# Zero-mean residual and block outputs in a four-layer, eight-block kernel: variances from sums of squares, scaling moved, a shorter angle prelude

### What is the reference?

```python
def _layernorm(x, eps=1e-05):
    m, v = mean(x, -1), var(x, -1)
    return (x - m) / sqrt(v + eps)

for block in (L0_attn, L0_ffn, L1_attn, L1_ffn, L2_attn, L2_ffn, L3_attn, L3_ffn):
    x = x + _layernorm(block(_layernorm(x)))
```

### What does the change do?

X is centred once on arrival, and every block output is made with zero mean: the output matrices (w_fc, the last Fourier matrix, W_out, wo2, w2f, wo3) and their biases are centred over the output channels in the kernel. A block output's variance is then the sum of its squares: one Square on ScalarE (scale 1/sqrt(128)) for four tiles and one reduce_sum on VectorE. VectorE adds the output to X by a fused multiply-add per tile, straight from PSUM; X's sum of squares comes from four Squares with accum_out on ScalarE; GpSimd makes two roots, each after an add of eps; VectorE scales X into XN without a shift. Biases come into PSUM by one bf16 matmul per group, with a matrix of 1/32 and the bias split into three bf16 parts. The RMS norm's scale of L1_attn is no longer applied to its output: SS, the mean square plus its eps, goes into the root as 1e-5 * SS ("later scaling"). The two blocks with a norm of their own keep bn_stats for it, and GpSimd adds the shift beta; in L1_ffn's and in the last tail the outputs' means are still taken. The two transpose banks alternate. In L1_attn's prelude the angle is held in turns, so that reduction takes one rounding and one subtraction, in two halves, cos comes from sin of a quarter turn less the angle's size, and the running sum over tiles is one scan. In L3_attn one multiplication moves to the end of VectorE's step and its sums have two buffers.

```diff
@@ helpers: the old ones (listed under the kernel before) go, these come
-def schedule(phases):
-def slot(phase, g):
-def statistics(c, v, tiles, sl, eps=1e-5):
-def tails(c, v, make, between=None, finish=None):
-def pool_tails(c, pool, phases, nv0, base, finish=False):
-def act_tails(c, act, phases, nv0, base, made=None, nt=None, bank=None):
...
+ROOT = D ** -0.5
+def rsqrt(c, pool, dst, src, eps):
+    if eps:
+        c.n_eps += 1
+        c.nc.gpsimd.tensor_scalar(dst, src, eps, None, ALU.add).then_inc(c.eps_added, 1)
+        pool.wait_ge(c.eps_added, c.n_eps)
+        src = dst
+    return c.nc.gpsimd.tensor_tensor(dst, src, c.MHALF[:, 0:GT], ALU.pow)
+def group(g):
+    return slice(GT * g, GT * g + GT)
+def square_y(c, act, g, y):
     nc = c.nc
+    if g >= 2:
+        act.wait_ge(c.v1_ready, c.n_y + g - 1)
+    nc.scalar.activation(c.SQ[:, g % 2, :, :], y, ACT.Square, scale=ROOT).then_inc(c.squared, 1)
+def sum_y(c, v, g, more=None):
+    nc = c.nc
+    v.wait_ge(c.squared, c.n_sq + g + 1)
+    ins = nc.vector.reduce_sum(c.V1[:, g, :], c.SQ[:, g % 2, :, :], axis=AX.X)
+    if more is not None:
+        c.dve.link(v, ins)
+        ins = nc.vector.scalar_tensor_tensor(c.V1[:, g, :], more[:, group(g)], 1e-5, c.V1[:, g, :], ALU.mult, ALU.add)
+    ins.then_inc(c.v1_ready, 1)
+def root_y(c, pool, g, eps=1e-5):
+    pool.wait_ge(c.v1_ready, c.n_y + g + 1)
+    rsqrt(c, pool, c.R1[:, g, :], c.V1[:, g, :], eps).then_inc(c.r1_ready, 1)
+def add_y(c, v, g, y):
+    v.wait_ge(c.r1_ready, c.n_y + g + 1)
     for j in range(GT):
...
+        last = c.nc.vector.scalar_tensor_tensor(c.X[:, GT * g + j, :], y[:, j, :], c.R1[:, g, j:j + 1],
+                                                c.X[:, GT * g + j, :], ALU.mult, ALU.add)
+    last.then_inc(c.x_added, 1)
+def square_x(c, act, g):
+    act.wait_ge(c.x_added, c.n_x + g + 1)
+    if c.n_x + g:
+        act.wait_ge(c.v2_ready, c.n_x + g)
     for j in range(GT):
...
+        last = c.nc.scalar.activation(c.SQX[:, j, :], c.X[:, GT * g + j, :], ACT.Square, scale=ROOT,
+                                      accum_out=c.V2[:, g, j:j + 1])
+    last.then_inc(c.v2_ready, 1)
+def root_x(c, pool, g):
+    pool.wait_ge(c.v2_ready, c.n_x + g + 1)
+    rsqrt(c, pool, c.R2[:, g, :], c.V2[:, g, :], 1e-5).then_inc(c.r2_ready, 1)
+def scale_x(c, v, g):
+    v.wait_ge(c.r2_ready, c.n_front + g + 1)
+    for j in range(GT):
+        t = GT * g + j
+        last = c.nc.vector.tensor_scalar(c.XN[:, t, :], c.X[:, t, :], c.R2[:, g, j:j + 1], None, ALU.mult)
+    last.then_inc(c.xs_ready, 1)
+def transpose_xn(c, pe, g):
+    n = c.n_front + g
+    bank = c.PS[6 + g % 2]
+    pe.wait_ge(c.xs_ready, n + 1)
+    if n >= 2:
+        pe.wait_ge(c.nt_ready, n - 1)
     for j in range(GT):
         last = c.nc.tensor.transpose(bank[:, P * j:P * j + P], c.XN[:, GT * g + j, :], c.w("ident"))
     last.then_inc(c.xs_transposed, 1)
+def copy_nt(c, act, g, nt):
+    act.wait_ge(c.xs_transposed, c.n_front + g + 1)
+    c.nc.scalar.activation(nt[:, GW * g:GW * g + GW], c.PS[6 + g % 2][:, :], ACT.Copy).then_inc(c.nt_ready, 1)
+def moments(c, v, g, y):
+    nc = c.nc
+    for j in range(GT):
+        last = nc.vector.bn_stats(c.ST[:, g, j, :], y[:, j, :])
+    c.dve.link(v, last)
+    for j in range(GT):
+        last = nc.vector.bn_aggr(c.MVO[:, g, j, :], c.ST[:, g, j, :])
+    return last
+def normalise(c, v, g, y, R):
+    for j in range(GT):
+        last = c.nc.vector.tensor_scalar(y[:, j, :], y[:, j, :], c.MVO[:, g, j, 0:1], R[:, g, j:j + 1],
+                                         ALU.subtract, ALU.mult)
+    c.dve.link(v, last)
+def root(c, pool, g, R):
+    return rsqrt(c, pool, R[:, g, :], c.MVO[:, g, :, 1], 1e-5)
...
@@ loads, VectorE and GpSimd
                 nc.gpsimd.memset(c.MHALF[:, :], -0.5).then_inc(const_ready, 1)
                 pool.wait_ge(const_ready, 1)
...
+                nc.gpsimd.memset(c.BONES[:, :], 1.0 / 32)
+                for g in range(G):
+                    pool.wait_ge(var_ready, g + 1)
+                    rsqrt(c, pool, c.R2[:, g, :], c.MV0[:, g, :, 1], 1e-5).then_inc(c.r2_ready, 1)
             @block.vector
             def _(v):
+                def centre(g):
+                    for j in range(GT):
+                        last = nc.vector.bn_stats(c.ST[:, g, j, :], c.X[:, GT * g + j, :])
+                    c.dve.link(v, last)
+                    for j in range(GT):
+                        last = nc.vector.bn_aggr(c.MV0[:, g, j, :], c.ST[:, g, j, :])
+                    last.then_inc(var_ready, 1)
+                    v.wait_ge(var_ready, g + 1)
+                    for j in range(GT):
+                        t = GT * g + j
+                        last = nc.vector.tensor_scalar(c.X[:, t, :], c.X[:, t, :], c.MV0[:, g, j, 0:1], None,
+                                                       ALU.subtract)
+                    c.dve.link(v, last)
                 for g in range(G):
                     v.wait_ge(x_loaded[g], 16)
...
+                    centre(g)
+                    scale_x(c, v, g)
+        c.n_front = G
...
@@ l0_attn
+                for g in range(G):
+                    act.wait_ge(h_ready, g + 1)
+                    if g >= 2:
+                        act.wait_ge(c.v1_ready, g - 1)
+                    for j in range(GT):
+                        last = nc.scalar.activation(c.SQ[:, g % 2, j, :], Y[:, GT * g + j, :], ACT.Square, scale=ROOT,
+                                                    accum_out=c.V1[:, g, j:j + 1])
+                    last.then_inc(c.v1_ready, 1)
+                for s in range(G + 1):
+                    if s < G:
+                        square_x(c, act, s)
+                    if s:
+                        copy_nt(c, act, s - 1, c.NT[1])
             @block.gpsimd
             def _(pool):
...
+                pool.wait_ge(centred, 1)
+                for g in range(G):
+                    nc.gpsimd.tensor_tensor(c.XN[:, group(g), :], c.XN[:, group(g), :], rep(w("bfc"), GT), ALU.add)\
+                        .then_inc(xb_ready, 1)
+                for g in range(G):
+                    root_y(c, pool, g)
+                for s in range(G + 2):
+                    if s < G:
+                        pool.wait_ge(c.own_scaled, s + 1)
+                        nc.gpsimd.tensor_tensor(Y[:, group(s), :], Y[:, group(s), :], rep(w("bet0"), GT), ALU.add)\
+                            .then_inc(c.own_ready, 1)
+                    if 0 <= s - 1 < G:
+                        pool.wait_ge(c.own_var, s)
+                        root(c, pool, s - 1, c.R1).then_inc(c.own_root, 1)
+                    if s >= 2:
+                        root_x(c, pool, s - 2)
             @block.vector
             def _(v):
+                two = w("wfc", 0, 2 * D).rearrange("p (k d) -> p k d", k=2)
+                dve.link(v, nc.vector.reduce_sum(c.MEANS[:, 0:2], two, axis=AX.X))
+                nc.vector.scalar_tensor_tensor(two, c.MEANS[:, 0:2].unsqueeze(2).to_broadcast([P, 2, D]), -1.0 / D, two,
+                                               ALU.mult, ALU.add).then_inc(centred, 1)
                 for b in range(B):
                     last = nc.vector.reduce_sum(NSUM[:, b:b + 1], c.NT[0][:, S * b:S * b + S], axis=AX.X)
                 last.then_inc(nsum_ready, 1)
@@ -393,22 +460,35 @@
                 dve.link(v, nc.vector.reduce_sum(L[:, :], LH[:, :, :], axis=AX.X))
                 dve.link(v, nc.vector.reciprocal(AS[:, :], L[:, :]))
                 dve.link(v, nc.vector.tensor_tensor(AS[:, :], AS[:, :], L[:, :], ALU.mult))
...
+                v.wait_ge(xb_ready, G)
+                for g in range(G):
                     for j in range(GT):
                         t = GT * g + j
...
+                        last = nc.vector.scalar_tensor_tensor(Y[:, t, :], FB[:, g // 2, :], AS[:, t:t + 1], c.XN[:, t, :],
                                                               ALU.mult, ALU.add)
...
+                    last.then_inc(h_ready, 1)
+                for s in range(G + 3):
+                    if s < G:
+                        g = s
+                        v.wait_ge(c.r1_ready, g + 1)
+                        for j in range(GT):
+                            t = GT * g + j
+                            last = nc.vector.scalar_tensor_tensor(Y[:, t, :], Y[:, t, :], c.R1[:, g, j:j + 1], w("gam0"),
+                                                                  ALU.mult, ALU.mult)
+                        last.then_inc(c.own_scaled, 1)
+                    if 0 <= s - 1 < G:
+                        g = s - 1
+                        v.wait_ge(c.own_ready, g + 1)
+                        moments(c, v, g, Y[:, group(g), :]).then_inc(c.own_var, 1)
+                    if 0 <= s - 2 < G:
+                        g = s - 2
+                        v.wait_ge(c.own_root, g + 1)
+                        normalise(c, v, g, Y[:, group(g), :], c.R1)
```

(182 more changed lines are left out.)

266 lines of the change are left out of this document (104 added, 162 removed).

### What does the profiler show before the change?

One profiled execution on the slowest core, in us unless ns is written; L12 is line 12 of the kernel. 1 busy time (PEld: TensorE's weight loads), 2 busy tenths in 40 slices (PEclk: granted clock), 3 DMA queues, 4 the chain that ended last, 5 costly groups with the idle time before them and its releaser, 6 DMA issues. The chain is left out here.

```text
span 1330.2 us, 13838 instructions
## 1 busy us (share of the span) xinstructions
PE 905.9 (68%) x4198; PEld 690.5 (52%) x4198; DVE 858.1 (65%) x1840; ACT 632.5 (48%) x1249; POOL 697.2 (52%) x578
## 2 busy tenths in 40 slices
PE   3903438886459999992350583776525999999994
PEld 1303326765437766772120362666423777777773
DVE  2785368886648876988599435897555455544444
ACT  3744523332537767773410552110423666666664
POOL 1043325554429978993310226663222677777784
PEclk9955559999659998997585595998655999999997
DMA  4000000000010000000000000000010100000001
GB/s 155 1 0 1 0 0 1 1 1 1 23 41 1 1 1 1 1 1 1 0 0 0 1 1 0 1 1 0 0 48 0 49 24 13 16 22 25 1 1 32
DMA packets 8984, 15.45 MB, mean 12 GB/s; under 512 B 456, under 2 KB 6608, under 8 KB 8784
## 3 DMA queue, kind: packets, MB, share of 16 engines
q1 hardware_dynamic: 8624, 10.50, 2.5%
q10 hardware_dynamic: 288, 4.09, 0.7%
HBM read 13.53 MB, written 1.05 MB: 11 GB/s over the span
## 5 line engine op out<-in xcount | busy, mean ns | idle before, releaser
L207 POOL TENSOR_TENSOR RSTD<-VPE,MHALF 128x4 f32<-128x4 f32 x72 | 82.7, 1148 | 294.5 <-DVE VPE L161 294.5
L1777 POOL TENSOR_TENSOR x_GS<-x_GF,x_GS 128x512 fp32r<-128x512 f32 x128 | 173.4, 1361 | 86.0 <-ACT x_GS L1755 83.1
L1208 POOL TENSOR_TENSOR m_HS<-m_HF,m_HS 128x512 fp32r<-128x512 f32 x128 | 188.9, 1504 | 23.8 <-DVE m_HF L1219 23.0
L1714 PE MATMUL PS<-x_NS,x_WU 128*128 128x512 f32 x768 | 190.2, 403 | 0.0
L1714 PEld LDWEIGHTS PS<-x_NS,x_WU 128*128 128x128 f32 x768 | 146.2, 191 | 31.7 <-DVE x_GF L1793 2.3
L1793 DVE SCALAR_TENSOR_TENSOR x_GF<-PS,W,x_GE 128x512 f32<-128x512 f32 x128 | 95.5, 750 | 103.9 <-ACT x_GE L1747 103.9
L243 PE MATMUL PS<-W,XN 128*128 128x128 f32 x128 | 34.0, 420 | 182.9 <-ACT XN L228 92.8
L243 PEld LDWEIGHTS PS<-W,XN 128*128 128x128 f32 x128 | 22.4, 212 | 192.7 <-ACT XN L228 182.0
L1166 PE MATMUL PS<-m_NS,m_WU 128*128 128x512 f32 x384 | 115.3, 438 | 0.0
L1178 PE MATMUL PS<-m_HS,m_WD 128*128 128x512 f32 x384 | 99.7, 395 | 2.7 <-issue 2.7
L1464 PE MATMUL PS<-h_PV,W 128*128 128x128 f32 x512 | 69.8, 301 | 41.7 <-DVE h_PV L1533 41.7
(11 more groups left out here) (357 smaller groups left out, 1927.2 us busy)
## 6 DMA issues: line engine op xcount, KB each, us to landing
x_W<-in_l3w SPq DMA_DIRECT2D x8, 512.0 KB, 3.7
W<-in_pack ACTq DMA_DIRECT2D x1, 3415.5 KB
m_W<-in_l1w SPq DMA_DIRECT2D x2, 1024.0 KB, 7.8
x_W<-in_l3w SPq DMA_DIRECT2D x8, 256.0 KB, 4.1
X<-in_x SPq DMA_DIRECT2D x4, 256.0 KB, 13.8
out<-X SPq DMA_DIRECT2D x4, 256.0 KB, 2.3
W<-in_pack ACTq DMA_DIRECT2D x1, 576.0 KB, 4.7
W2S<-in_b2s SPq DMA_DIRECT2D x1, 8.0 KB
```

The lines of the kernel that those rows point to most:

```text
L207: c.nc.gpsimd.tensor_tensor(c.RSTD[:, sl, :], c.VPE[:, sl, :], c.MHALF[:, 0:GT], ALU.pow).then_inc(c.rstd_ready, 1)
L1208: nc.gpsimd.tensor_tensor(HS[i % 3][:, 1, k, :], HF[i % 3][:, k, :], HS[i % 3][:, 0, k, :].bitcast(F32), ALU.subtract).then_inc(low_ready, 1)
L1714: last = nc.tensor.matmul(PS[XB[q % 3] + half][:, :], WU[e % 2][:, a, F3 * half + P * k:F3 * half + P * k + P], NS[:, b, GW * g:GW * g + G ...
L1777: nc.gpsimd.tensor_tensor(GS[i % 2][:, 1, k, :], GF[p % 4][:, :], GS[i % 2][:, 0, k, :].bitcast(F32), ALU.subtract).then_inc(gl_ready, 1)
```

### How long did it take before?

| | |
|---|---|
| median of 3 runs | 1332.68 us (1332.55 to 1338.3) |
| profiled execution | 1331.95 us, span 1330.2 us, mean granted TensorE clock 0.828 of full speed |
| PE / DVE / ACT / POOL busy | 905.9 / 858.1 / 632.5 / 697.2 us (68 / 65 / 48 / 52% of the span) |
| L207 POOL, 1/sqrt | 72 x 1148 ns, idle before it 294.5 us, all until DVE L161 |
| L228 ACT, scale and shift in place | 482 ns each, four in 1.65 us |
| L243 PE, turning XN | 128 matmuls, 34.0 us busy, idle before them 182.9 us |

### What did the forecast say?

Tails and angle prelude were taken as engine chains wholly on the path, expert stages as TensorE-bound. Terms 37 + 14 + 3 + 12 + 3 - 2.5 = 66.5 us took 1332.7 to 1266 us; forecast 1268, range 1250 to 1292.

### Did it help?

Faster: a run takes 6.2% less time than it did.

The kernel after takes 1252.8 us (median of 4 runs, 1250.04 to 1253.85) where the kernel before took 1334.6 us in the same comparison: a ratio of 0.938, 95% interval 0.935 to 0.941. The profiled execution took 1252.24 us, its span is 1250.4 us, the mean granted clock 0.845 of full speed.

What follows compares the result with a forecast made beforehand.

Steps and rivals of the forecast that it cites:

- the engine that was to pace a tail: In the two-phase tails, ScalarE was forecast to set the pace at about 3.3 us per group.
- The tails are a round trip on the path: In the tails TensorE only turns tiles; time is a round trip VectorE, GpSimd, ScalarE, VectorE, wholly on the path.
- the expert stages stay as they are: The two expert stages, bound by TensorE, were forecast not to change.
- 37 us for five tails: Five two-phase tails: ScalarE at 3.3 us per group, 1.4 us less three times, latency 3 us less; 7.5 us per tail.
- 3 us less latency per tail: Two-phase tails: means, shift and one 1.65 us scaling go, a pow with an add of eps stays; about 3 us less.
- 3 us for L3_attn's reordering: In L3_attn, the changed order of operations was forecast to save perhaps 3 us.
- 14 us for the two three-phase tails: Three-phase tails: adds 5.9 us apart fall to about 4.2 us, with GpSimd's beta add; 7 us each, 14 us.
- 12 us for the prelude: Angle prelude: fused steps, clipping and cos steps go, halves overlap ScalarE's sines, a scan replaces adds; end about 12 us earlier.
- 3 us for the last tail: The last tail of the kernel was forecast to give 3 us.
- 2.5 us of cost: Losses: centring 1408 columns beside L0_ffn's matrices, 1.5 us, and a serial start, 1 us.
- The way to the other side: Squares over 1 us each make ScalarE pace seven tails over 6 us per group, ending about 1342 us; slower 0.02.

### Why was the prediction right, and where its terms were off?

The forecast was 1268 us, range 1250 to 1292, from a sum of 66.5 us. The kernel took 1252.8 us against 1334.6: 82 us less. Direction and range held, the range only just: its lower end was 2.8 us away, and the sum was 15 us short. That it came so close is partly luck, since the engine that was to pace a tail was the wrong one, two terms were too small by 8 and 10 us, and three others too favourable by 1 to 2 us each.

The main cause of the measured outcome is that in the five two-phase tails the residual adds of the four groups follow one another faster. These tails took 155.2 us before and 109.9 us after, 45.3 of the 80 us between the two traces, and 31.2 of the 45.3 lie between the first add and the last. Before, VectorE had 4.65 us of work per group without a gap, and TensorE's order made it wait besides; after, it has 2.7 us per group and waits for GpSimd. The rest, 8.6 and 5.5 us, is a shorter way to the first add and behind the last. From the traces, summed over the five tails, in us:

| kernel | to the first add | first to last add (mean distance) | from the last add | sum |
|---|---|---|---|---|
| before | 40.9 | 73.7 (4.91) | 40.6 | 155.2 |
| before, TensorE makes all products first | 40.9 | 62.6 (4.17) | 40.6 | 144.1 |
| after, but statistics and scaling as before, means back | 37.7 | 55.6 (3.70) | 38.6 | 131.9 |
| the same without the means | 34.1 | 47.9 (3.19) | 34.3 | 116.3 |
| after, but statistics by bn_stats on VectorE | 31.4 | 55.3 (3.69) | 35.9 | 122.6 |
| after | 32.3 | 42.5 (2.83) | 35.1 | 109.9 |
| after, one more ScalarE copy per group | 32.3 | 42.5 (2.83) | 40.2 | 115.0 |
| after, without the adds of eps | 32.0 | 37.4 (2.49) | 35.6 | 105.0 |

Step by step: TensorE making all products before it turns anything, 11.1 us (that edit alone, in the kernel before, took it from 1337.0 to 1323.7 us); the bias or scale step and the add of eps off VectorE, together with outputs scaled in PSUM and a second bank, 12.2 us; the negated mean, its product on GpSimd and the shift on ScalarE, 15.6 us (with the means put back the kernel went from 1258.3 to 1275.6 us); sums of squares, fused adds and scaling on VectorE together, 6.4 us. The distance of the adds is not the whole of it: the kernel with the means back and the one with bn_stats have the same, 3.70 and 3.69 us, and differ by 9.3 us, nearly all of it ahead of the first add and behind the last. Of the 15.6 us of the means 7.9 lie there.

The rest of the gain is L3_attn's order, 13.3 us, L1_attn's prelude, 12.8 us, and the two three-phase tails, 12.1 us; the start and L0_ffn's matrices gave 3.6 us back.

Point by point:

- **The tails are a round trip on the path, and the expert stages stay as they are.** Right. TensorE was busy 906 us before and 904 us after. The expert stage of L3_ffn took 339.8 and 339.2 us.
- **37 us for five tails, since ScalarE would pace them at 3.3 us per group, 1.4 us less than the 4.7 us before, and 3 us less latency per tail.** Of this, 21 us were for the pace (1.4 us, three times, in five tails) and 15 for the latency; that makes 36, and the forecast rounded each tail up to 7.5. The latency was right: 14.1 us. The pace gave 31.2 us and its mechanism was wrong. Four Squares with sums, put at 2 us, took 1.28 us, and ScalarE did not set the pace: in the middle of a tail it was busy 6.5 of 10 us and waited ahead of its Squares, and one more copy of 0.55 us per group, behind the copies of the turned groups, cost 1.0 us per tail and not 2.2. There the groups came 2.74 us apart, at GpSimd's pace: its two roots of about 1.37 us each, with their adds of eps, follow one another without a gap, and leaving out the adds of eps took 5.1 us off the time between the adds. In L2_ffn's tail TensorE's products paced the groups, 3.79 us each.
- **TensorE's order in a tail was not named.** It was in the diff, and the trace of before showed VectorE standing 1.31 us for a product that stood behind a turn. It is worth 11.1 us, a quarter of what the tails gained. A part of it was in the sum without a name: the 4.7 us of before is the mean of 4.65, 6.06 and 3.54 us, and the 6.06 has that stall in it.
- **3 us for L3_attn's reordering.** This is the term that was most mis-sized: the stage went from 131.8 to 118.1 us with the edit alone, in the kernel before. VectorE had stood 15.3 us in six waits, up to 4.8 us each, in front of a product that needed TensorE's sums, in all but the last with 2.3 us of independent work queued right behind it. Four of the six, 7.1 us, stood behind sums that took 5.46 to 5.86 us at a granted clock of about 0.7, where most took 3.84 us at 1.00; the other two, 8.2 us, were in the last two steps, where VectorE had no next group's reductions to do meanwhile. With the product moved to the end of the step the wait was 3.5 us, a step without a wait went from 6.42 to 6.26 us, and one step's sums were slow instead of five. That stage's stretches of 16 us had granted clocks between 0.61 and 1.00; a mean busy share hides them.
- **14 us for the two three-phase tails.** 12.1 us, but split 9.8 and 2.3. L1_ffn's tail now mixes and measures all four groups before it normalises the first: its first residual add starts 24.2 us after the stage's first matmul, where it started after 18.5 us. The four adds then lie 12.0 us apart from first to last instead of 18.2, which little more than wins this back. No run took one of these tails alone.
- **12 us for the prelude.** 12.8 us. The trace shows what was read: one VectorE chain of full-width steps, cut in number and in two halves that overlap ScalarE. No run took it alone; it took 37.5 us in all three traces of kernels with the old prelude and 24.7 us in all six with the new one.
- **3 us for the last tail, 2.5 us of cost.** 0.9 us and 3.6 us.
- **The way to the other side, Squares that do not overlap at over 1 us each.** It did not come: each took 0.29 to 0.31 us, and the reading of the sum (0.19 us) overlapped the next.

What stays open: the 12.2 us of bias step, eps, PSUM and second bank were not split; the three-phase tails and the prelude had no run of their own; and the kernel without the adds of eps was only 1 us faster where the tails alone lost 4.9, because other stages of that execution were longer.

### What carries over to other kernels?

In a stage of short operations, write down for each engine what it does per group and add the gaps: the engine without gaps is the pace, and small steps that serve bookkeeping (a negated mean, an add of eps, a bias) cost their length and hand-over in every group if they stand on it. With only four groups, count the way to the first result and behind the last one as well: here it was over half of the tails' time, and two kernels with the same pace differed by 9 us in it. Read the order of an in-order queue for an instruction that waits while independent work stands behind it; moving it gave 13.7 us in one stage and 11.1 us over five tails, with no work removed. Algebra that makes a term vanish (a mean that is zero) pays through the operations that disappear on all three engines. What one part is worth depends on the others: sums of squares instead of bn_stats gave 12.7 us with the scaling on VectorE, and together with that scaling 6.4 us.

### What did the runs show of the hardware?

- In these traces a bias operand read from memory lengthens a short ScalarE instruction: four scalings of 128x128 took 1.65 us with bias and scale tiles, 1.28 us with the scale tile alone, 1.11 us with that and in place in PSUM (1.48 us there with the bias). The Trainium skill, ScalarE: Activation LUTs, section "What ACT_TABLE_LOAD costs", gives about 93 ns for each pointer operand; the difference here, (1.65 - 1.28) / 4 = 0.093 us, agrees.
- A sum output on ScalarE came with a second instruction of 0.19 us for each Square of 0.29 to 0.31 us, but four Squares with sums still took 1.28 us in a row.
- A GpSimd power of 128x4 elements took 1.04 us, an add of the same size 0.23 us and a product 0.20 us, with the same amount of data.
- The same 32 instructions of TensorE's sums took 3.84 us in a stretch with a granted clock of 1.00 and 5.46 us in one with 0.69 on average; VectorE waited 1.69 us behind the slower one, and not behind the faster one just before it.
